# Order of the cosine product, the projection items and the closing products in a one-core transformer layer

**Trace summary.** The page is one execution under the profiler, slowest core; times in us unless marked ns, Lnnn a source line. Parts: engine busy times, 40 slices in busy tenths (PEclk is TensorE's granted clock), DMA queues, the critical chain, the costliest instruction groups (busy, mean ns, idle before and its releaser), DMA issues.

```text
span 658.1 us, 10333 instructions
## 1 busy us (share of the span) xinstructions
PE 638.4 (97%) x3064; PEld 532.5 (81%) x3064; DVE 463.0 (70%) x927; ACT 418.6 (64%) x1362; POOL 477.2 (73%) x437
## 2 busy tenths in 40 slices
PE   7999999899999999999999999999999899989997
PEld 6888888688888888888888888887888788867876
DVE  6765535667777777777777777767776677698583
ACT  3546535757776767677777777676877676765320
POOL 4678844677878878787868787878897878676440
PEclk9999999989999999999999999999999999999999
DMA  7557545534343444434343444343445432332011
GB/s 268 187 183 241 203 175 205 157 112 128 121 128 117 130 127 140 135 107 144 112 141 115 145 130 128 113 130 121 136 129 148 141 113 80 113 96 67 17 65 64
DMA packets 86264, 87.37 MB, mean 133 GB/s; under 512 B 8512, under 2 KB 58432, under 8 KB 86208
## 3 DMA queue, kind: packets, MB, share of 16 engines
q1 hardware_dynamic: 86208, 86.71, 41.0%
HBM read 55.22 MB, written 31.46 MB: 132 GB/s over the span
## 4 chain that ended last, share of the span: by engine, by line
PE 52%; DVE 18%; ACT 12%; DMA 7%; POOL 5%; issue 4%; SPq 2%; ACTq 0%; DVEq 0%; POOLq 0%
ACT work L789 5%; PE sc L576 5%; DMA squares_moved<-work 5%; PE ob L488 5%; PE ob L489 5%; PE ob L490 5%; PE pj L490 4%; PE pj L488 4%; PE pj L489 4%; ACT rope_sin L728 4%; DVE pT L1141 3%; PE tu L488 2%; PE tu L490 2%; PE tu L489 2%; DVE pj L1100 2%
## 5 line engine op out<-in xcount | busy, mean ns | idle before, releaser
L789 ACT ACTIVATE work<-sc,row_min 128x128 f32<-128x128 f32 (+3 forms) x400 | 125.6, 333 | 101.7 <-DVE row_min L1124 101.7
L932 POOL TENSOR_TENSOR rope_sin<-rope_sin,sin_sb 128x512 f32<-128x512 f32 x64 | 83.0, 1298 | 36.9 <-ACT rope_sin L728 36.9
L488 PE MATMUL pj<-xT_hi,wq_hi 128*128 128x512 f32 x256 | 106.1, 414 | 0.0
L490 PE MATMUL pj<-xT_hi,wq_lo 128*128 128x512 f32 x256 | 100.0, 391 | 0.0
L489 PE MATMUL pj<-xT_lo,wq_hi 128*128 128x512 f32 x256 | 99.9, 390 | 0.0
L1137 DVE STREAM_TRANSPOSE work<-work 128x512 f32<-128x512 f32 x64 | 45.5, 711 | 60.8 <-ACT work L801 54.9
L789 ACT ACTIVATION_READ_ACCUMULATOR work<-sc,row_min 128x1 f32 x400 | 83.8, 210 | 0.0
L938 POOL TENSOR_TENSOR work<-work,inv_sum 128x256 f32<-128x256 f32 x64 | 39.2, 613 | 59.0 <-DVE inv_sum L1131 59.0
L728 ACT ACTIVATE rope_sin<-pj 64x512 f32<-64x512 f32 x128 | 75.9, 593 | 8.6 <-PE pj L490 6.4
L945 POOL TENSOR_TENSOR pT<-pT,own_keys 128x512 fp32r<-128x512 f32 x48 | 75.9, 1582 | 3.4 <-ACT pT L728 3.4
L1141 DVE TENSOR_TENSOR pT<-work,pT 128x512 fp32r<-128x512 f32 x64 | 73.3, 1145 | 7.0 <-ACT pT L728 7.0
(11 more groups left out here) (273 smaller groups left out, 1551.3 us busy)
## 6 DMA issues: line engine op xcount, KB each, us to landing
squares_moved<-work SPq DMA_DIRECT2D x64, 256.0 KB, 2.4
work<-squares_moved SPq DMA_DIRECT2D x256, 64.0 KB, 1.9
raw<-in_wq SPq DMA_DIRECT2D x32, 256.0 KB, 2.8
v_sb<-values SPq DMA_DIRECT2D x32, 256.0 KB, 3.4
raw<-in_wo SPq DMA_DIRECT2D x32, 256.0 KB, 2.7
values<-pT SPq DMA_DIRECT2D x10, 512.0 KB, 4.3
keys<-k_stage SPq DMA_DIRECT2D x16, 256.0 KB, 2.8
k_sb<-keys SPq DMA_DIRECT2D x16, 256.0 KB, 2.8
```

The source lines that it names most:

```text
L488: nc.tensor.matmul(dst, lhs[0], rhs[0], start=start, stop=False)
L490: return nc.tensor.matmul(dst, lhs[1], rhs[0], start=False, stop=stop)
L789: last = nc.scalar.activation(to, of, ACT.Exp, bias=low, scale=-1.0, accum_out=row_sum[:, i, m, n:n + 1])
L932: nc.gpsimd.tensor_tensor(rope_sin[:, :], rope_sin[:, :], sin_sb[:, :], ALU.mult).then_inc(q_scaled, 1)
```

**Timings so far.**

| what | value |
|---|---|
| time, median of 3 runs | 658.0 us (657.36 to 658.1) |
| profiled execution, its own time | 659.87 us |
| profiled execution, span | 658.1 us |
| TensorE matmul busy | 638.4 us, 97% of the span |
| TensorE weight load busy (overlaps) | 532.5 us, 81% |
| VectorE, ACT, GpSimd busy | 463.0, 418.6, 477.2 us |
| mean granted TensorE clock | 0.994 |

**Computes.**

```python
def attn(x, wq, wk, wv, wo):
    q, k, v = rope(x @ wq), rope(x @ wk), x @ wv
    scores = einsum('bqhgd,bshd->bhgqs', q, k) * 128 ** -0.5
    allowed = (j <= i) & (j > i - 128)
    p = softmax(where(allowed, scores, neg))
    return einsum('bhgqs,bshd->bqhgd', p, v) @ wo

def ffn(x):
    base = x @ W_base.T + b_base
    gate = softmax(x @ W_gate.T)
    thr = sigmoid(x @ W_thr + b_thr) * 0.125
    w = maximum(gate - thr, 0); w = w / sum(w)      # sum 0 -> 1
    return base + einsum('ner,ne,eor->no', x @ A_w, w, B_w) * 2

x = x + attn(layernorm(x), wq, wk, wv, wo)
x = x + ffn(layernorm(x))
```

**Modification.** Five things move. Items 24 to 31 lie in six slots with two, two and then one each, where they lay in five with two, two, two and then one each, and the last item's bank is another. At a unit's last head the cosine product of the query stands ahead of the transposition of the squares on VectorE. In the closing slots the output projection stands ahead of the value product, base 2 goes later, the down products one slot earlier, the transposition of the first low-rank rows ahead of an output projection, and the gates of the first half into the slots. y is normalised on ACT, as rstd * x + shift, with the shift -mean * rstd made by two small operations on GpSimd, where VectorE did it in one operation. On ACT, the first pair of exponentials stands ahead of the split of y.

```diff
--- before.py
+++ after.py
@@ -73,7 +73,7 @@
 
 TICKS = 24
 FIRST_HEAD = 20
-IN_SLOTS = [[24, 25], [26, 27], [28, 29], [30], [31]]
+IN_SLOTS = [[24, 25], [26, 27], [28], [29], [30], [31]]
 
 
 def items_at(tick):
@@ -174,6 +174,7 @@
         moments = sb("moments", [P, BLOCKS, 2])
         rstd = sb("rstd", [P, BLOCKS])
         var_eps = sb("var_eps", [P, BLOCKS])
+        shift = sb("shift", [P, BLOCKS])
         minus_half = sb("minus_half", [P, 1])
         ag_sb = sb("ag_sb", [P, KT * GCOLS])
         bt_sb = sb("bt_sb", [P, 1])
@@ -205,7 +206,7 @@
             return tu_bank if at % 2 and at < LAST_TWO else pv_bank
 
         def bank_of(n):
-            return item_bank[n % 4 if n + 1 < len(ITEMS) else 1]
+            return item_bank[n % 4 if n + 1 < len(ITEMS) else 0]
 
 
         probs = work[:, 0:2, :].rearrange("p b (c m n) -> p b c m n", c=QB, m=QB)
@@ -318,6 +319,8 @@
         resid_added = sem("resid_added")
         bias_in = sem("bias_in")
         up_in = sem("up_in")
+        mean_turned = sem("mean_turned")
+        shift_ready = sem("shift_ready")
         y_normed = sem("y_normed")
         yT_done = sem("yT_done")
         yT_ready = sem("yT_ready")
@@ -601,8 +604,6 @@
                 g = group_of(w)
                 pe.wait_ge(oT_lo_ready, at + 1)
                 wait(pe, resid_added, at)
-                if at == 0:
-                    pe.wait_ge(item_taken, len(ITEMS))
                 for h in range(PER_GROUP):
                     n = g * PER_GROUP + h
                     if batch_of(w) == 0 and i == 0:
@@ -686,10 +687,6 @@
                     project_head(s + 1)
                 for n in items_at(TICKS + s):
                     project_item(n)
-                if s == SLOTS + 4:
-                    base(2)
-                if 5 <= s < SLOTS + 5:
-                    probs_v(s - 5)
                 if s == SLOTS + 1:
                     base(0)
                 if s == SLOTS + 2:
@@ -697,16 +694,21 @@
                 if s == SLOTS + 3:
                     down_and_gate(0)
                     down_and_gate(1)
+                    down_and_gate(2)
                 if s == SLOTS + 4:
-                    down_and_gate(2)
+                    down_and_gate(3)
+                    base(2)
                 if s == SLOTS + 5:
-                    down_and_gate(3)
-                if s >= 6:
+                    transpose_lora(0)
+                if s > SLOTS:
+                    out_projection(s - 6)
+                if 5 <= s < SLOTS + 5:
+                    probs_v(s - 5)
+                if 6 <= s <= SLOTS:
                     out_projection(s - 6)
                 if s >= SLOTS - 1:
                     transpose_y(s - SLOTS + 1)
             base(3)
-            transpose_lora(0)
             for b in range(QB, BLOCKS - 1):
                 down_and_gate(b)
             transpose_y(7)
@@ -819,6 +821,12 @@
                     for n in range(4):
                         act.wait_ge(k_out[n], 16 * UNITS // 4)
                 copy(oT[:, at % 2, 0, :], values_bank(at)[:, :]).then_inc(oT_hi_ready, 1)
+
+            def normalise_y(b):
+                act.wait_ge(shift_ready, b + 1)
+                wait(act, yT_done, b - 2)
+                nc.scalar.activation(normed_y(b), resid[:, b, :], ACT.Identity, bias=shift[:, b:b + 1], scale=rstd[:, b:b + 1])\
+                    .then_inc(y_normed, 1)
 
             def y_split(b):
                 src = pj_bank[0]
@@ -869,10 +877,11 @@
                 if s:
                     for n in items_at(TICKS + s - 1):
                         take_item(n)
+                if LAG <= s < SLOTS + LAG:
+                    exp_pair(s - LAG, 0)
                 if SLOTS <= s:
                     y_split(s - SLOTS)
                 if LAG <= s < SLOTS + LAG:
-                    exp_pair(s - LAG, 0)
                     exp_pair(s - LAG, 1)
                 if s + 1 < SLOTS and last_head(s + 1):
                     swap(s + 1)
@@ -880,6 +889,13 @@
                     normalise(s - LAG)
                 if s + 1 < SLOTS and not last_head(s + 1):
                     swap(s + 1)
+                if s == SLOTS + 5:
+                    up_split()
+                    lora_copy(0)
+                if s == SLOTS + 4:
+                    gate_exp(0)
+                if s >= SLOTS - 1:
+                    normalise_y(s - SLOTS + 1)
                 if LAG < s <= SLOTS + LAG:
                     zT_split(s - LAG - 1)
                 if 5 <= s < SLOTS + 5:
@@ -888,10 +904,8 @@
                     weight_split(at)
                 if s % PER_GROUP == 0 and 0 < s <= SLOTS:
                     vd_split(s // PER_GROUP - 1)
-            up_split()
-            gate_exp(0)
             y_split(6)
-            lora_copy(0)
+            normalise_y(7)
             y_split(7)
             gate_exp(1)
             lora_copy(1)
@@ -926,6 +940,15 @@
                 kind, number = ITEMS[n]
                 if kind == "k":
                     k_scale(number)
+
+            def y_shift(b):
+
+                pool.wait_ge(moments_ready, BLOCKS + b + 1)
+                nc.gpsimd.tensor_scalar(shift[:, b:b + 1], moments[:, b, 0:1], -1.0, None, ALU.mult).then_inc(mean_turned, 1)
+                pool.wait_ge(mean_turned, b + 1)
+                pool.wait_ge(rstd_ready, BLOCKS + b + 1)
+                nc.gpsimd.tensor_tensor(shift[:, b:b + 1], shift[:, b:b + 1], rstd[:, b:b + 1], ALU.mult)\
+                    .then_inc(shift_ready, 1)
 
             def q_scale(s):
                 pool.wait_ge(q_swapped, s + 1)
@@ -1023,6 +1046,7 @@
                     vd_low(s // PER_GROUP - 1)
                 if s - 7 >= LAST_R:
                     block_rstd(s - 7 - LAST_R, BLOCKS + s - 7 - LAST_R + 1)
+                    y_shift(s - 7 - LAST_R)
                 if LAG <= s < SLOTS + LAG:
                     normalise(s - LAG)
                 if s < SLOTS and s % PER_GROUP == 1:
@@ -1035,8 +1059,9 @@
                     own_high(s - LAG - 1)
                 if s >= SLOTS:
                     add_bias(s - SLOTS)
+            up_low()
             block_rstd(BLOCKS - 1, 2 * BLOCKS)
-            up_low()
+            y_shift(BLOCKS - 1)
             for b in range(BLOCKS - 2, BLOCKS):
                 add_bias(b)
 
@@ -1149,12 +1174,6 @@
                 b = batch_of(unit_of(at)) * QB + at % QB
                 dve.wait_ge(out_done, at + 1)
                 TT(resid[:, b, :], ob_bank[:, :], resid[:, b, :], ALU.add).then_inc(resid_added, 1)
-
-            def normalise_y(b):
-                dve.wait_ge(rstd_ready, BLOCKS + b + 1)
-                wait(dve, yT_done, b - 2)
-                nc.vector.tensor_scalar(normed_y(b), resid[:, b, :], moments[:, b, 0:1], rstd[:, b:b + 1],
-                                        ALU.subtract, ALU.mult).then_inc(y_normed, 1)
 
             def y_low(b):
                 dve.wait_ge(y_hi_ready, b + 1)
@@ -1274,23 +1293,23 @@
                     inverse(s - LAG)
                 if s >= SLOTS:
                     y_low(s - SLOTS)
-                if s - 7 >= LAST_R:
-                    normalise_y(s - 7 - LAST_R)
+                if s == SLOTS + 4:
+                    gates(0)
+                if s + 1 < SLOTS and last_head(s + 1):
+                    q_cos(s + 1)
                 if LAG <= s < SLOTS + LAG:
                     transpose_squares(s - LAG)
-                if s + 1 < SLOTS:
+                if s + 1 < SLOTS and not last_head(s + 1):
                     q_cos(s + 1)
                 if s + 1 < SLOTS and last_head(s + 1):
                     q_add(s + 1)
                 if LAG < s <= SLOTS + LAG:
                     zT_low(s - LAG - 1)
-            gates(0)
+            lora_low(0)
             add_out(SLOTS - 1)
             dve.wait_ge(resid_added, SLOTS)
             block_moments(BLOCKS - 1)
-            lora_low(0)
             y_low(6)
-            normalise_y(7)
             for b in range(QB):
                 finish(b)
             y_low(7)
```

**Predicted.** The prediction took TensorE to bound the kernel, its matrix work unchanged, so only waits and lower-clock time could be won: 658.0 - 4.5 - 1.5 - 1.0 = 651.0 us, between 646.5 and 656.0.

**Effect.** Change in run time: -1.3%.

| | before | after |
|---|---|---|
| time, median of 4 runs each | 658.05 us (657.36 to 658.59) | 649.42 us (648.58 to 649.92) |
| ratio, with its 95% interval | | 0.9868 (0.9851 to 0.9885) |
| profiled execution: own time, span | 659.87 us, 658.1 us | 649.10 us, 647.3 us |
| TensorE matmul busy | 638.4 us | 632.5 us |
| mean granted TensorE clock | 0.994 | 0.999 |

The kernel is 8.6 us faster. The two profiled executions lie further apart, 10.8 us: the one of before is 1.8 us slower than its median.

What follows compares the result with a forecast made beforehand.

Steps and rivals of the forecast that it cites:

- 4.5 us on the items: Start of the head loop: moving one item of about 2.7 us removes waiting and probably the clock's fall, 4.5 us together.
- 1.5 on the cosine product: A unit's last head: the rotated query's sum comes some 0.6 us earlier, winning 1.5 of 3.5 us of waits.
- 1.0 on the closing slots: The end: base products or an output fill waits for GpSimd, normalised y and gated rows, winning 1.0 of 3.1 us.
- the fall of the clock: After the waits at 128 to 132 us: 6.00 us at granted clock 0.50, about 3.0 us lost, probably avoided.
- the two added GpSimd operations: On each block's path at the end: about 0.5 us, eating part of what ACT's shorter normalisation saves.
- The way to a slower time: Transposition 0.67 us later in 16 units, value products held 0.3 us each, y path 0.5 longer: about 661 us; slower 0.07.

**Why the prediction was right in its total and wrong in its terms.**

The forecast was 651.0 us with a range from 646.5 to 656.0; 649.42 was measured. TensorE's matrix work did set the time, and the gain is waits taken away. But the forecast put 4.5 us on the items, 1.5 on the cosine product and 1.0 on the closing slots, and the parts by themselves gave 1.5, 6.0 and 0.55. Errors of size in opposite directions cancelled, so that the total fitted is luck.

**The main cause is the place of the cosine product.** Put alone into the kernel before, it took the time from 658.04 to 652.03 us; taken out of the changed kernel, the time rose from 649.42 to 655.45. At a unit's last head the cosine product, ready at 385.03 us in the trace of before, started 1.39 us later, because it stood behind a transposition that waits for ACT and then takes 0.71 us itself. So the sum came 0.6 us late, and the first scores of the next unit started 0.56 us after the last output product instead of 0.22. The forecast named this mechanism, and the 0.6 us are what the traces show: from the start of GpSimd's sine product to the sum's start it took 1.98 us (385.14 to 387.12) before and 1.39 (378.50 to 379.89) after.

**What failed there is the price of a wait.** The forecast took the row of TensorE's waits for the rotated query, 3.5 us in 7 waits, as all that could be won, and counted 1.5 of it. In that row it was nearly right: with the cosine product alone 1.4 us of it went, and what is left is two waits, of 0.46 and 1.67 us, that stayed. But 6.0 us were won. First, the row counts only every second unit: the buffers of the rotated query alternate, and the other units stand in another row, 1.2 us in 7 waits, which went too. Second, a short wait of TensorE costs more than its row says. At the boundary between units near 388 us before and 381 us after, 0.18 us are recorded and 0.45 us lost. A matmul of 512 columns is recorded with 0.39 us while the next one starts 0.23 us after it; the 0.16 us of overlap are lost as well when the next one has to wait. The scores that restart then take 0.92 us to the next product instead of 0.81, another 0.11. 0.18 + 0.16 + 0.11 = 0.45. A regular unit takes 31.19 us before and 30.73 with the cosine product alone, 0.46 less, and thirteen times that is 6.0 us. The traces of before and after part by 5.9 us over these thirteen units; there it is an average, since some units of the kernel after took 30.85 to 31.1 us.

The Trainium skill has the reason for the overlap on its page "TensorE: Matmul & The Clock Gate", sections "Step-by-step: what each phase is for" and "Single matmul latency": the drain of one matmul hides behind the next, and a single bf16 matmul of N columns has a latency of (398 + N) / 2.4 ns, which makes 379 ns for 512, against 216 ns from start to start. The float32r matmuls of these traces lie near both, at 390 ns and 230 ns; no run here tried another N for the form.

**The items' term was mis-sized the other way, twice.** The forecast had moving one item take away 2.3 us of waiting at the start of the head loop and, with it, the fall of the clock, of whose 3.0 us it counted 2.2. The 2.8 us of waits at the second value product became 1.3, and the fall of the clock went away: with the items alone the mean clock was 0.999 or more in 8 runs of 8. But that saved 1.5 us and not 4.5.

The price of the clock was read from one execution. That execution, at 659.87 us, was slower than any of 20 timed runs of the same kernel (656.92 to 659.37), and its mean clock of 0.994 was reached by only one of them; 14 had 0.996 or 0.997 and five had 0.999 or 1.0. Those five had a median of 657.38 us and the other fifteen one of 658.08: by these medians, from groups that overlap, the fall cost about 0.7 us where it happened, and it did not always happen. With only the closing slots changed, where the same waits stand, the two groups don't overlap: five runs with a mean clock of 0.997 or less had a median of 657.77 us, five with 1.0 one of 656.63, a price of 1.1 us. One reason shows in the profiled execution of that kernel, which kept the clock: TensorE came to the first scores of unit 1 early and waited 0.74 us for the rotated query, where the one at half the clock did not wait. The Trainium skill says in "Part 1: The HAM clock gate" of the same page that for one kernel the number of matmuls at the lower level varies from run to run, and says it of a kernel's start. Here it is the mean clock that varies, in 15 runs against 5; in the profiled execution it fell in mid-kernel, after 128 us, and for the timed runs no trace shows where.

The waiting was mostly handed on: with the items alone TensorE came sooner to the first scores of units 0, 1 and 2 and waited 0.74, 1.34 and 0.68 us for the rotated query, so that from 100 to 140 us it waited 3.4 us in all, against 3.6 before. The query's own chain over ACT, GpSimd and VectorE set the pace there, not TensorE. With the cosine product in its new place as well, these waits are 0.74 and 0.71 us and the third is gone.

**The closing slots gave 0.55 us where 1.0 were counted** (interval from nothing to 0.2%). The forecast counted on products put in front of the waits for GpSimd and for y. A value product's wait of 0.8 us went and that for the gated rows fell from 0.5 to 0.2 us; but the output product that now stands ahead of a value product waits 0.9 us for the sum of the output before, the wait for normalised y went from 0.5 us to 0.8 in four pieces, and the 1.3 us wait for GpSimd stayed. So the recorded waits add up to 3.1 us before and after, and which of the moves gave the 0.55 us stays open. The forecast's 0.5 us for the two added GpSimd operations is what they took (572.55 to 573.07 us, 0.52). But ACT's normalisation, at 0.81 us a block on average, was only 0.13 us shorter than VectorE's 0.94. Whether ACT's share of this is a gain was not tried by itself.

**The way to a slower time did not come about.** The forecast saw a slower time if the transposition came a cosine product (0.67 us) later in each unit and held up the value products. It did not come later: in the kernels before and after it starts within 0.04 us of the end of ACT's normalisation at 14 of the 15 last heads that have one, and in the kernel after the cosine product ends just then; at the other it starts 0.70 us after it before and 0.75 after. With the cosine product moved alone no value product waits between 138 and 500 us.

**What to carry to other kernels.**

Where an engine is busy for 97% of the span, its many short waits, one per outer iteration, can be worth more than the long wait that stands out, as they were here: add up every buffer's row, and price a TensorE wait from start to start against an undisturbed stretch, not by the wait shown. In an engine's list, an operation that is ready should not stand behind one that waits for another engine when it fits into that wait, above all if something on the critical engine hangs on it. And a clock fall seen in one profile is priced by the times and mean clocks of all timed runs before it enters a sum.

**What the runs showed of the hardware.**

A wait of 0.18 us in a stream of 128x512 float32r matmuls cost 0.45 us. After two waits of 1.4 us each, the granted clock fell to 0.50 in the profiled execution of the kernel before and stayed at 1.00 in that of the kernel with only the closing slots changed. By the mean clock of the timed runs it fell in 15 of 20 of the first kernel and in 5 of 10 of the second; of the two kernels with the items in six slots but the cosine product in its old place it fell in none of 15.

Normalising a 128x512 block of y took VectorE between 0.54 and 1.51 us, and ACT 0.80 to 0.82 us in all 8 blocks. These are the instructions of the line in the kernel before (duration in ns: min, median, max):

```profile
L1156 DVE TENSOR_SCALAR q_even<-resid,moments,rstd x5: 539/670/1502, 589.5 to 634.2; 128x512 f32<-128x512 f32 x5
L1156 DVE TENSOR_SCALAR stage<-resid,moments,rstd x3: 543/828/1507, 582.9 to 626.2; 128x512 f32<-128x512 f32 x3
```

and of the one in the kernel after:

```profile
L828 ACT ACTIVATE q_even<-resid,shift,rstd x5: 800/813/816, 580.7 to 622.7; 128x512 f32<-128x512 f32 x5
L828 ACT ACTIVATE stage<-resid,shift,rstd x3: 804/815/815, 573.1 to 618.7; 128x512 f32<-128x512 f32 x3
```

VectorE's two longest, of 1.50 and 1.51 us, fell beside GpSimd's addition of the bias to the block before, which started 0.06 to 0.07 us before them. In the kernel after, the same addition started 0.08 us before three of ACT's, and those took 0.81 to 0.82 us like the others. That the addition is what slowed VectorE is not shown: no run here took it away.
